# Attention with key/value, x and null transposes moved to the bank of the value products, on one core

## The chip, the core and the metric

The program runs on one core of a Trainium2 chip. The metric is the device time of one execution in microseconds (us); lower is better. The five engines are named as in the profile: PE (TensorE, matrix products and transposes; PEld is its loading of weights), DVE (VectorE), ACT (ScalarE), POOL (GpSimd) and SP (which here only starts DMAs).

## What is computed

A residual block of causal attention with 16 heads that share one key and one value head, on x of shape (16, 512, 512); one extra "null" key and value stand in front of the row, and the bias depends on the distance of two positions:

```python
xn = ln(x, g_norm)
q = (xn @ Wq).reshape(b, n, HEADS, DIM_HEAD).transpose(0, 2, 1, 3)
kv = xn @ Wkv
k, v = (kv[..., :DIM_HEAD], kv[..., DIM_HEAD:])
k = jnp.concatenate([nk, k], axis=1)
v = jnp.concatenate([nv, v], axis=1)
q = l2norm(q) * q_scale
k = l2norm(k) * k_scale
sim = jnp.einsum('bhid,bjd->bhij', q, k) * SCALE + attn_bias   # causal, masked
attn = jax.nn.softmax(sim, axis=-1)
out = jnp.einsum('bhij,bjd->bhid', attn, v)
out = out.transpose(0, 2, 1, 3).reshape(b, n, HEADS * DIM_HEAD)
return x + ln(out @ Wout, g_out)
```

## The kernel before

A tile is 128 rows of one batch element: 64 tiles, four to a batch element, j = 0 to 3. The rows of tile j see 128(j+1) keys, so n = 128, 256, 384 or 512 columns of scores. Everything is float32; a product of two matrices is made of three products of high and low halves (`three`, L310: lines L312, L313, L314).

Each engine has one written-out program: `run` (L194) walks tiles t, and in each the steps h = 0 to 15, and calls the engine's `step`. Engines meet by semaphores only; `need` is a wait for one. So the order of an engine's instructions is fixed by the text and by the table of step numbers in L52 to L60. Step h of tile t does for head h of the tile:

- PE: scores of head h (L419, L420) into one of three banks; it waits until DVE has finished with that bank three heads ago (`biased`).
- DVE: adds the bias, takes the row's maximum (L701). ACT: the exponential (L525). In every fourth step ACT, DVE (den, rden, L715, L717) and POOL (null_p L763, probs L767) normalise four heads.
- PE: transposes the probabilities of head h-8 (L386) into one of two banks; heads from 8 on belong to the tile before. ACT copies the even heads out (L469), DVE the odd ones (L639); the next transpose into that bank waits for the copy.
- At steps 0 and 8, PE multiplies eight transposed heads with v (L401) into the bank `o_bank`; ACT and DVE take it out as oT_h (L505) and oT_l.

Between these lie the pieces for the neighbouring tiles, placed by the table. For the tile after (U): transposes of x (L325, step 1), key/value product (L334, KV_AT 4), queries in two halves of four chunks each (L345, Q_AT), their copies, squares (ACT L491, L493) and sums (DVE L643, L647), the reciprocal norms (POOL L756), the normalised queries q_norm in four parts (POOL L777, NORM_AT), their transposes (PE L361, QT_AT) and high and low halves (ACT q_hh L499, DVE q_l L625 by `lo_half` L221). For the tile before (O): the transpose of the null weights (L330), the output product in eight chunks (L371, OUT_AT, closed by L376), its layer norm (DVE L684 to L691, FINISH_AT), and y (L725, Y_AT). The parts share two banks: m1 holds x transposes, key/value, query half 0 and the output; m0 holds the null transpose, query half 1, the key transpose (L351) and the query transposes.

Of the kernel before, what the change touches and what calls it, by code (L numbers as in the profile page):

```python
# [22 lines left out]
def cond_attention_kernel(nc, x, cond, mask, g_norm, wq, wkv, q_scale, k_scale, null_bias,  # L23
                          w0, b0, g0, w1, b1, g1, w2, b2, wout, g_out, table_dram, out):
    f32, f32r, u8 = mybir.dt.float32, mybir.dt.float32r, mybir.dt.uint8
    ALU = mybir.AluOpType
# [3 lines left out]
    P = 128  # L30
# [21 lines left out]
    X_AT, KV_AT, NULL_AT, KT_AT = 1, 4, 6, 11  # L52
    Q_AT = ((5, 5, 6, 6), (8, 8, 8, 9))
    Q_DONE = (6, 9)
    OUT_AT, OUT_DONE = (9, 10, 10, 11, 12, 12, 13, 14), 14
    FINISH_AT, Z_AT, Y_AT = 15, 15, 19

    NORM_AT, NORM_TILE = (10, 11, 14, 2), (1, 1, 1, 0)
    QT_AT, QT_TILE = (13, 15, 2, 4), (1, 1, 0, 0)
    STATS_AT, X_NORM_AT = 6, 8  # L60
# [5 lines left out]
    with ctx:  # L66
# [209 lines left out]
        def _(pe):  # L276
# [39 lines left out]
            def piece(b, j, h):  # L316
# [4 lines left out]
                if h == X_AT and up:  # L321
                    need(pe, x_norm_done, U + 1)
                    need(pe, z_done, U - 2)
                    for c in range(DC):
                        last = nc.tensor.transpose(m1[:, c * P:(c + 1) * P], x_norm[:, c * P:(c + 1) * P], ident[:])  # L325
                    last.then_inc(xT_made, 1)
                if h == NULL_AT and down:
                    need(pe, null_p_done, 4 * O + 4)
                    need(pe, qTl_ready, min(4 * U, 4 * TILES))
                    nc.tensor.transpose(m0[0:96, 0:P], null_p[:, oj % 2].rearrange("p a h -> p (a h)"), ident[:]).then_inc(null_pT_made, 1)  # L330
                if h == KV_AT and up:
                    need(pe, xTl_ready, U + 1)
                    for c in range(DC):
                        last = three(m1[:, 0:KVN], xT_h[:, c, :], xT_l[:, c, :], wk_h[:, c, :], wk_l[:, c, :], c == 0, c == DC - 1)  # L334
                    last.then_inc(kv_made, 1)
                for half, bank in ((0, m1), (1, m0)):
                    for c in range(DC):
                        if h == Q_AT[half][c] and up:
                            if c == 0 and half:
                                need(pe, qTl_ready, 4 * U)  # L340
                                need(pe, null_pT_ready, U - 1)
                            elif c == 0:
                                need(pe, kv_copied, U + 1)
                            cols = slice(half * HALF, (half + 1) * HALF)
                            last = three(bank[:], xT_h[:, c, :], xT_l[:, c, :], wq_h[:, c, cols], wq_l[:, c, cols], c == 0, c == DC - 1)  # L345
                            if c == DC - 1:
                                last.then_inc(q_made[half], 1)
                if h == KT_AT and up:
# [14 lines left out]
                for p in range(PAIRS):  # L363
                    if h == OUT_AT[p] and down:
                        if p == 0 and up:
                            need(pe, norm2_done[0], U + 1)
                        elif p == 0:
                            need(pe, null_pT_ready, O + 1)
                        if p % 4 == 0:
                            need(pe, oTl_ready, 2 * O + p // 4 + 1)  # L370
                        last = three(m1[:], oT_h[:, p, :], oT_l[:, p, :], wo_h[:, p, :], wo_l[:, p, :], p == 0, False)  # L371
                        if p % 4 == 3:
                            last.then_inc(oT_used, 1)
                        if p == PAIRS - 1:
                            need(pe, null_pT_ready, O + 1)
                            nc.tensor.matmul(m1[:], null_pT[:], null_w[:], start=False, stop=True).then_inc(out_made, 1)  # L376

            def step(b, j, h):
# [13 lines left out]
                if there and hh % GROUP == GROUP - 1:  # L392
# [5 lines left out]
                    need(pe, oTl_ready, 2 * T + g)  # L398
                    for k in range(jj + 1):
# [26 lines left out]
        def _(act):  # L426
# [35 lines left out]
            def step(b, j, h):  # L462
# [9 lines left out]
                if up and h == X_AT:  # L472
                    need(act, xT_made, U + 1)
                    nc.scalar.activation(xT_h[:].rearrange("p c n -> p (c n)"), m1[:], ACT.Copy).then_inc(xTh_ready, 1)
                if real(b, j, -1) and h == NULL_AT:
# [3 lines left out]
                    nc.scalar.activation(null_pT[:], m0[0:96, 0:P], ACT.Copy).then_inc(null_pT_hi, 1)  # L479
                if up and h == KV_AT:  # L480
                    need(act, kv_made, U + 1)
                    need(act, v_copied, U - 1)
                    nc.scalar.activation(kv[:, uj % 2, :], m1[:, 0:KVN], ACT.Copy).then_inc(kv_copied, 1)  # L483
                    need(act, kv_copied, U + 1)
                    nc.scalar.activation(k_squares[:], kv[:, uj % 2, 0:DH], ACT.Square,
                                         accum_out=norm2[:, uj % 2, H:H + 1]).then_inc(k_sq, 1)
                for half, bank in ((0, m1), (1, m0)):
                    if up and h == Q_DONE[half]:
# [47 lines left out]
        def _(dve):  # L536
# [73 lines left out]
            def step(b, j, h):  # L610
                up, (ub, uj) = real(b, j, 1), where(b, j, 1)
                U = tile_of(ub, uj)
                if real(b, j, -1) and h == NULL_AT + 1:
                    ob, oj = where(b, j, -1)
                    need(dve, null_pT_hi, tile_of(ob, oj) + 1)
                    lo_half(nc.vector, null_pT[32:64, :], m0[32:64, 0:P], null_pT[32:64, :]).then_inc(null_pT_ready, 1)
                if up and h == X_AT + 1:
                    need(dve, xTh_ready, U + 1)
# [213 lines left out]
```

## Time and profile before

| | us |
|---|---|
| three runs, median (lowest, highest) | 2176.81 (2176.75, 2177.94) |
| the profiled execution | 2176.93 |
| its span, first to last instruction | 2175.1 |
| PE busy | 1999.5 |
| DVE busy | 1681.6 |
| ACT busy | 1299.6 |
| POOL busy | 1288.2 |

The profiled execution is 1.8 us longer than its span, and 0.1 us from the median. The granted clock of PE is 0.987 of full speed over the span. "Busy" of PE is modelled: a transpose is shown with 0.27 us, though the next one may start 0.11 us after it.

### The profile page before, as it was taken

How to read it: one execution, taken by the hardware profiler on the slowest of the kernel's cores; microseconds unless marked ns; L12 is line 12 of the kernel's file. 1: busy time of each engine (PE TensorE's matmuls, PEld its weight loads, DVE VectorE, ACT ScalarE, POOL GpSimd, SP SyncE). 2: the span in 40 equal slices, each digit the busy share in tenths (PEclk: the TensorE clock that was granted, in tenths of full speed). 3: DMA queues.
4: the chain of work that ended last, by engine and by line, in shares of the span. 5: the costliest groups of instructions: out<-in, count | busy, mean ns of one | idle time of the engine just before them, and what ended most of it. 6: DMA issues, size and time to landing. Idle time of an engine off the chain costs nothing.

```text
span 2175.1 us, 38994 instructions
## 1 busy us (share of the span) xinstructions
PE 1999.5 (92%) x11288; PEld 1492.8 (69%) x11288; DVE 1681.6 (77%) x5007; ACT 1299.6 (60%) x3965; POOL 1288.2 (59%) x1550
## 2 busy tenths in 40 slices
PE   4589999999999999999999999999999999999997
PEld 1377777777677677777767767777777777776775
DVE  6577787887778787787877778788777878877775
ACT  3266565666666566665666666566666656666664
POOL 0166566566566666566665656666565655665663
PEclk9689999999999999999999999999999999999999
DMA  4200000000000000000000000000000000000000
GB/s 138 94 1 22 20 11 21 21 12 21 21 13 18 22 20 12 20 22 11 20 22 14 18 20 17 15 21 12 20 22 21 11 22 21 12 20 22 11 16 15
DMA packets 28400, 48.56 MB, mean 22 GB/s; under 512 B 4368, under 2 KB 6928, under 8 KB 28192
## 3 DMA queue, kind: packets, MB, share of 16 engines
q1 hardware_dynamic: 28192, 46.07, 6.7%
q8 instruction: 96, 1.57, 0.3%
q14 instruction: 112, 0.92, 0.1%
HBM read 29.24 MB, written 16.82 MB: 21 GB/s over the span
## 4 chain that ended last, share of the span: by engine, by line
PE 53%; issue 15%; POOL 13%; DVE 12%; ACT 4%; DMA 2%; SPq 1%; DVEq 0%; ACTq 0%; POOLq 0%
PE bank L312 9%; PE bank L401 9%; PE bank L313 8%; PE bank L314 8%; POOL probs L767 8%; PE bank L386 6%; DVE probs L701 4%; PE bank L419 4%; PE bank L420 4%; PE bank L361 2%; DVE probs L639 2%; POOL rnorm L756 2%; DMA x_in<-in_x 1%; POOL q_norm L777 1%; ACT probs L525 1%
## 5 line engine op out<-in xcount | busy, mean ns | idle before, releaser
L525 ACT ACTIVATE probs<-probs,neg_max 128x512 f32<-128x512 f32 (+3 forms) x1024 | 575.3, 562 | 597.8 <-DVE neg_max L701 594.3
L701 DVE CUSTOM_DVE_ANT_0 probs<-bank,bias,neg_null_s 128x512 f32<-128x512 f32 (+3 forms) x1024 | 559.1, 546 | 317.8 <-PE bank L420 277.7
L767 POOL TENSOR_TENSOR probs<-probs,rden 128x1024 f32<-128x1024 f32 (+3 forms) x512 | 634.5, 1260 | 0.0
L386 PE MATMUL bank<-ident,probs 128*128 128x128 f32 x2560 | 455.6, 276 | 63.0 <-ACT probs L469 49.0
L386 PEld LDWEIGHTS bank<-ident,probs 128*128 128x128 f32 x2560 | 316.0, 141 | 135.3 <-POOL probs L767 51.5
L763 POOL TENSOR_TENSOR null_p<-null_e,rden 128x12 f32<-128x12 f32 x256 | 53.6, 209 | 592.9 <-DVE rden L717 592.9
L469 ACT ACTIVATE probs<-bank 128x512 f32<-128x512 f32 (+3 forms) x512 | 215.0, 420 | 159.0 <-PE bank L401 154.4
L401 PE MATMUL bank<-probs,v 128*64 128x512 f32 x1280 | 303.8, 604 | 1.4 <-issue 1.4
L419 PE MATMUL bank<-k_hl,q_hh 128*128 128x256 f32 (+2 forms) x768 | 293.6, 383 | 0.0
L756 POOL TENSOR_TENSOR rnorm<-norm2c,neg_half 128x8 f32<-128x8 f32 x128 | 210.9, 1648 | 110.4 <-DVE norm2c L647 108.7
L777 POOL TENSOR_TENSOR q_norm<-q_raw,rnorm 128x512 f32<-128x512 f32 x256 | 266.3, 1040 | 0.1
L312 PE MATMUL bank<-wq_h,xT_h 128*128 128x512 f32 x512 | 227.2, 444 | 37.6 <-ACT kv L483 24.4
L420 PE MATMUL bank<-k_hm,q_l 128*128 128x256 f32 (+2 forms) x768 | 259.8, 338 | 0.0
L639 DVE COPY probs<-bank 128x512 f32<-128x512 f32 (+3 forms) x512 | 245.9, 480 | 3.3 <-PE bank L386 1.0
L312 PE MATMUL bank<-wo_h,oT_h 128*128 128x512 f32 x512 | 228.5, 446 | 0.0
L221 DVE TENSOR_TENSOR q_l<-bank,q_hh 64x512 fp32r<-64x512 f32 x256 | 174.0, 680 | 60.5 <-ACT q_hh L499 60.4
L419 PEld LDWEIGHTS bank<-k_hl,q_hh 128*128 128x128 f32 x768 | 145.6, 190 | 94.8 <-issue 78.7
L313 PE MATMUL bank<-wq_l,xT_h 128*128 128x512 f32 x512 | 204.7, 400 | 0.0
L314 PE MATMUL bank<-wq_h,xT_l 128*128 128x512 f32 x512 | 203.8, 398 | 0.0
L314 PE MATMUL bank<-wo_h,oT_l 128*128 128x512 f32 x512 | 201.3, 393 | 0.0
L313 PE MATMUL bank<-wo_l,oT_h 128*128 128x512 f32 x512 | 201.1, 393 | 0.0
L525 ACT ACTIVATION_READ_ACCUMULATOR probs<-probs,neg_max 128x1 f32 x1024 | 192.7, 188 | 0.0
(128 smaller groups left out, 3587.1 us busy)
## 6 DMA issues: line engine op xcount, KB each, us to landing
x_in<-in_x SPq DMA_DIRECT2D x64, 256.0 KB, 2.9
out<-y SPq DMA_DIRECT2D x64, 256.0 KB, 3.2
bias<-bias_table SPq DMA_DIRECT2D x4, 1024.0 KB, 11.0
probs<-in_L_cond_Wq SPq DMA_DIRECT2D x1, 2048.0 KB, 13.3
probs<-in_L_cond_Wout SPq DMA_DIRECT2D x1, 2048.0 KB, 14.9
bias<-in_L_cond_w SPq DMA_DIRECT2D x1, 1024.0 KB, 8.8
mask_u<-in_mask_BxS_bf SPq DMA_DIRECT2D x16, 64.0 KB, 3.2
bias<-in_L_cond_b SPq DMA_DIRECT2D x2, 256.0 KB, 6.2
```

The lines of the kernel that those rows point to most:

```text
L312: nc.tensor.matmul(dst, a_h, b_h, start=first, stop=False)
L313: nc.tensor.matmul(dst, a_h, b_l, start=False, stop=False)
L314: return nc.tensor.matmul(dst, a_l, b_h, start=False, stop=last)
L386: last = nc.tensor.transpose(pT_bank[hh % 2][:, k * P:(k + 1) * P], probs[:, s % TR, k * P:(k + 1) * P], ident[:])
L401: last = nc.tensor.matmul(o_bank[i * DH:(i + 1) * DH, :], v[:, k, :], probs[:, TR + i:TR + PR:2, k * P:(k + 1) * P], start=(k == 0), stop= ...
L419: nc.tensor.matmul(bank[:, 0:n], q_hh[:, h, :], hl, start=True, stop=False)
L420: nc.tensor.matmul(bank[:, 0:n], q_l1[:, h, :], hm, start=False, stop=True).then_inc(scores_made, 1)
L525: nc.scalar.activation(probs[:, (T * H + e) % TR, 0:n], probs[:, (T * H + e) % TR, 0:n], ACT.Exp, bias=neg_max[:, ej % 2, e:e + 1], scale= ...
L639: nc.vector.tensor_copy(probs[:, TR + hh % PR, 0:n], pT_bank[1][:, 0:n]).then_inc(pT_odd, 1)
L701: nc.vector.tensor_tensor_reduce(out=probs[:, (T * H + h) % TR, 0:n], in0=score_bank[(j * H + h) % SR][:, 0:n], in1=bias[:, h, 0:n][:, ::- ...
L767: nc.gpsimd.tensor_tensor(probs[:, at:at + 2, 0:n], probs[:, at:at + 2, 0:n], rden[:, qj % 2, lo:lo + 2].unsqueeze(2).to_broadcast([P, 2, ...
L777: nc.gpsimd.tensor_tensor(q_norm[:, slot, :, :], heads.unsqueeze(2).to_broadcast([P, 4, 2, DH]), rnorm[:, vj % 2, 4 * i:4 * i + 4].unsquee ...
```

## The change

The transposes of x, the key/value product and the null transpose go from m1 and m0 into `o_bank`, between the products with v; x and key/value are made for the tile after next. The wait of query half 0 is for the transposed x and for m1 (no longer for the key/value copy), that of half 1 loses the null transpose; the two products with v get one wait each instead (null transpose, key/value copy). The tables put queries, output chunks, layer norm and y at other steps, and on POOL q_norm stands in front of the scaling of the same step. ACT's copies read `o_bank` in the same way and are left out here.

```diff
-    X_AT, KV_AT, NULL_AT, KT_AT = 1, 4, 6, 11
-    Q_AT = ((5, 5, 6, 6), (8, 8, 8, 9))
-    Q_DONE = (6, 9)
-    OUT_AT, OUT_DONE = (9, 10, 10, 11, 12, 12, 13, 14), 14
-    FINISH_AT, Z_AT, Y_AT = 15, 15, 19
-
-    NORM_AT, NORM_TILE = (10, 11, 14, 2), (1, 1, 1, 0)
-    QT_AT, QT_TILE = (13, 15, 2, 4), (1, 1, 0, 0)
-    STATS_AT, X_NORM_AT = 6, 8
+    STATS_AT, X_NORM_AT, X_AT, KV_AT = 6, 10, 11, 14
+    Q_AT = ((1, 1, 2, 2), (5, 5, 6, 7))
+    Q_COPY_AT, Q_SUM_AT = (3, 7), (5, 8)
+    NULL_AT, KNORM_AT, KT_AT = 4, 7, 10
+    OUT_AT, OUT_DONE = (6, 7, 9, 9, 10, 11, 12, 13), 13
+    FINISH_AT, Z_AT, Y_AT = 14, 14, 18
+
+    NORM_AT, NORM_TILE = (7, 7, 12, 0), (1, 1, 1, 0)
+    QT_AT, QT_TILE = (12, 15, 1, 2), (1, 1, 0, 0)
...
                 for half, bank in ((0, m1), (1, m0)):
                     for c in range(DC):
                         if h == Q_AT[half][c] and up:
                             if c == 0 and half:
                                 need(pe, qTl_ready, 4 * U)
-                                need(pe, null_pT_ready, U - 1)
                             elif c == 0:
-                                need(pe, kv_copied, U + 1)
+                                need(pe, xTl_ready, U + 1)
+                                need(pe, z_done, U - 2)
...
+                nxt, L = real(b, j, 2), tile_of(*where(b, j, 2))
+                if h == X_AT and nxt:
+                    need(pe, x_norm_done, L + 1)
+                    need(pe, oTl_ready, 2 * (L - 2))
+                    for c in range(DC):
+                        last = nc.tensor.transpose(o_bank[:, c * P:(c + 1) * P], x_norm[:, c * P:(c + 1) * P], ident[:])
+                    last.then_inc(xT_made, 1)
+                if h == NULL_AT and down:
+                    need(pe, null_p_done, 4 * O + 4)
+                    need(pe, oTl_ready, 2 * O + 1)
+                    nc.tensor.transpose(o_bank[0:96, 0:P], null_p[:, oj % 2].rearrange("p a h -> p (a h)"), ident[:]).then_inc(null_pT_made, 1)
+                if h == KV_AT and nxt:
+                    need(pe, xTl_ready, L + 1)
+                    for c in range(DC):
+                        last = three(o_bank[:, 0:KVN], xT_h[:, c, :], xT_l[:, c, :], wk_h[:, c, :], wk_l[:, c, :], c == 0, c == DC - 1)
+                    last.then_inc(kv_made, 1)
...
                     need(pe, oTl_ready, 2 * T + g)
+                    if g:
+                        need(pe, null_pT_ready, T + 1)
+                    elif real(bb, jj, 2):
+                        need(pe, kv_copied, T + 3)
...
-                if real(b, j, -1) and h == NULL_AT + 1:
+                if real(b, j, -1) and h == NULL_AT + 2:
...
-                    if up and h == Q_DONE[half] + 1:
+                    if up and h == Q_SUM_AT[half]:
...
-                if up and h == KV_AT + 2:
+                if up and h == 0:
                     need(dve, k_sq, U + 1)
...
-                if up and h == KV_AT + 5:
+                if up and h == KNORM_AT:
                     need(dve, k_rnorm_done, U + 1)
...
                 for half in range(2):
-                    if up and h == Q_DONE[half] + 2:
+                    if up and h == Q_SUM_AT[half] + 1:
...
+                for i in range(4):
+                    if h == NORM_AT[i] and real(b, j, NORM_TILE[i]):
...
+                        need(pool, rnorm_done, 2 * V + i // 2 + 1)
+                        need(pool, qT_made, 4 * V + i - 1)
...
                 qb, qj, qh, there = head_at(b, j, h, 1)
                 if there and h % QUAD == 0:
...
-                for i in range(4):
-                    if h == NORM_AT[i] and real(b, j, NORM_TILE[i]):
...
-                if up and h == KV_AT + 2:
+                if up and h == 1:
                     need(pool, k_norm2c_done, U + 1)
```

Line numbers in the changed kernel are some lines higher: L386 becomes L387, L401 L406, L419 L424, L361 L376, L330 L357, L701 L708, L639 L646, L725 L732, L684 L691, L643 L650, L656 L663.

PE, up to the queries of step 5, in a tile of 384 columns. Names: ident,probs is a transpose of probabilities, wk the key/value product, q_hh the scores. Before, from the transpose of step 3:

```order
L386 MATMUL bank<-ident,probs 128x128 [waits pT_odd,scaled]
...
L419 MATMUL bank<-k_hl,q_hh 128x384 [waits biased]
...
L386 MATMUL bank<-ident,probs 128x128 [waits pT_even,scaled]
...
L312 MATMUL bank<-wk_h,xT_h 128x144 [waits xTl_ready]
...
L361 MATMUL bank<-ident,q_norm 128x128 [waits qTl_ready,q_norm_done]
...
L419 MATMUL bank<-k_hl,q_hh 128x384 [waits biased,qTl_ready]
...
L386 MATMUL bank<-ident,probs 128x128 [waits pT_odd,scaled]
...
L312 MATMUL bank<-wq_h,xT_h 128x512 [waits kv_copied]
```

and of the change, from the transpose of step 2:

```order
L387 MATMUL bank<-ident,probs 128x128 [waits pT_even,scaled]
...
L312 MATMUL bank<-wq_h,xT_h 128x512
...
L376 MATMUL bank<-ident,q_norm 128x128 [waits qTl_ready,q_norm_done]
...
L424 MATMUL bank<-k_hl,q_hh 128x384 [waits biased]
...
L387 MATMUL bank<-ident,probs 128x128 [waits pT_odd,scaled]
...
L387 MATMUL bank<-ident,probs 128x128 [waits pT_even,scaled]
...
L357 MATMUL bank<-ident,null_p 96x128 [waits oTl_ready,null_p_done]
L424 MATMUL bank<-k_hl,q_hh 128x384 [waits biased,qTl_ready]
...
L387 MATMUL bank<-ident,probs 128x128 [waits pT_odd,scaled]
...
L312 MATMUL bank<-wq_h,xT_h 128x512 [waits qTl_ready]
```

The key/value product and the query transpose of step 4 are gone from here; half 0 of the queries and the last query transpose stand in step 2 instead, and steps 3 and 4 hold little but scores and transposes of probabilities.

DVE, steps 2 and 3 of the same tile (the row with neg_max<- or neg_max in its name is the bias and maximum; q_l the low half of a query transpose; y the residual output). Before:

```order
L701 ISA probs,neg_max<-bank,bias,neg_null_s 128x384 [waits pT_made,scores_made]
...
L221 TENSOR_TENSOR q_l<-bank,q_hh 64x512 [waits qTh_ready]
L639 COPY probs<-bank 128x256 [waits pv_made,pT_made]
L701 ISA probs,neg_max<-bank,bias,neg_null_s 128x384 [waits pT_made,scores_made]
...
L708 TENSOR_TENSOR null_d<-neg_max,neg_null_s 128x4 [waits biased]
L725 SCALAR_TENSOR_TENSOR y<-y,o_rs,x_in 128x512 [waits o_rs_done,z_done]
```

and of the change:

```order
L708 ISA probs,neg_max<-bank,bias,neg_null_s 128x384 [waits pT_made,scores_made]
...
L732 SCALAR_TENSOR_TENSOR y<-y,o_rs,x_in 128x512 [waits o_rs_done,z_done]
L221 TENSOR_TENSOR q_l<-bank,q_hh 64x512 [waits qTh_ready]
L646 COPY probs<-bank 128x256 [waits pv_made,pT_made]
L708 ISA probs,neg_max<-bank,bias,neg_null_s 128x384 [waits pT_made,scores_made]
...
L715 TENSOR_TENSOR null_d<-neg_max,neg_null_s 128x4 [waits biased]
```

y and the last q_l now stand in front of the copy of the odd head in step 3; the low half of x is gone from step 2.

DVE, the end of the tile, from step 13. Before:

```order
L221 TENSOR_TENSOR q_l<-bank,q_hh 64x512 [waits qTh_ready]
L701 ISA probs,neg_max<-bank,bias,neg_null_s 128x384 [waits pT_made,scores_made]
...
L639 COPY probs<-bank 128x384 [waits pv_made,pT_made]
L684 BN_STATS o_st<-bank 128x6 [waits out_made]
L686 BN_AGGR o_mv<-o_st 128x2 [waits o_st_done]
L688 TENSOR_SCALAR o_ve<-o_mv 128x1 [waits o_mv_done]
L691 SCALAR_TENSOR_TENSOR y<-bank,o_mv,g_out_b 128x512 [waits y_stored1]
L701 ISA probs,neg_max<-bank,bias,neg_null_s 128x384 [waits pT_made,scores_made]
```

and of the change:

```order
L221 TENSOR_TENSOR q_l<-bank,q_hh 64x512 [waits qTh_ready]
L646 COPY probs<-bank 128x384 [waits pv_made,pT_made]
L708 ISA probs,neg_max<-bank,bias,neg_null_s 128x384 [waits pT_made,scores_made]
...
L691 BN_STATS o_st<-bank 128x6 [waits out_made]
L693 BN_AGGR o_mv<-o_st 128x2 [waits o_st_done]
L695 TENSOR_SCALAR o_ve<-o_mv 128x1 [waits o_mv_done]
L698 SCALAR_TENSOR_TENSOR y<-bank,o_mv,g_out_b 128x512 [waits y_stored1]
L708 ISA probs,neg_max<-bank,bias,neg_null_s 128x384 [waits pT_made,scores_made]
...
L646 COPY probs<-bank 128x384 [waits pv_made,pT_made]
```

The copy of the odd head of step 15 (the last COPY row) stood in front of the layer norm of the output (o_st, o_mv, o_ve, y), and now stands behind it.

## Rows read from the trace of the kernel before

**Rows 1.** The page, busy time of each engine (share, instructions).
```profile
PE 1999.5 (92%) x11288; PEld 1492.8 (69%) x11288; DVE 1681.6 (77%) x5007; ACT 1299.6 (60%) x3965; POOL 1288.2 (59%) x1550
```

**Rows 2.** Groups by line: busy us, mean ns; idle us before, with releasers.
```profile
L386 PE MATMUL bank<-ident,probs 128*128 128x128 f32 x2560 | 455.6, 276 | 63.0 <-ACT probs L469 49.0 <-POOL probs L767 7.4 <-DVE probs L639 4.8
...
L312 PE MATMUL bank<-wq_h,xT_h 128*128 128x512 f32 x512 | 227.2, 444 | 37.6 <-ACT kv L483 24.4 <-DVE null_pT L221 11.6
...
L361 PE MATMUL bank<-ident,q_norm 128*128 128x128 f32 x1024 | 159.7, 280 | 11.9 <-POOL q_norm L777 8.8 <-DVE k_hl L221 0.7 <-DVE q_l L221 0.4
```

**Rows 3.** Waits, whole run: engine, line, awaited; us in total, times, longest.
```profile
PEld bank L386 <- POOL probs L767: 51.5, 65, 1.4
...
PE bank L386 <- ACT probs L469: 49.0, 81, 0.9
```

**Rows 4.** Timeline of PE, steps 4 and 5 of a 512-column tile: start, us, instruction.
```profile
1096.59 0.52 PE L386 MATMUL bank<-ident,probs 128*128 128x128 f32 x3 [0.91 <-ACT probs L469]
1096.86 0.31 PE L312 MATMUL bank<-wk_h,xT_h 128*128 128x144 f32 x1
...
1098.24 0.62 PE L361 MATMUL bank<-ident,q_norm 128*128 128x128 f32 x4
...
1100.33 0.51 PE L312 MATMUL bank<-wq_h,xT_h 128*128 128x512 f32 x1 [0.68 <-ACT kv L483]
...
1100.91 0.40 PE L314 MATMUL bank<-wq_h,xT_l 128*128 128x512 f32 x1
```

**Rows 5.** Timeline of PE, scores of steps 6 and 7, 512-column tile.
```profile
1104.14 0.39 PE L419 MATMUL bank<-k_hl,q_hh 128*128 128x512 f32 x1
...
1104.85 0.48 PE L419 MATMUL bank<-k_hl,q_hh 128*128 128x512 f32 x1
```

**Rows 6.** The same of a 128-column tile.
```profile
1012.04 0.22 PE L419 MATMUL bank<-k_first,q_hh 128*128 128x128 f32 x1
...
1012.59 0.31 PE L419 MATMUL bank<-k_first,q_hh 128*128 128x128 f32 x1
```

**Rows 7.** Timeline of DVE, steps 3 and 6 of the 512-column tile.
```profile
1096.96 0.68 DVE L221 TENSOR_TENSOR q_l<-bank,q_hh 64x512 fp32r<-64x512 f32 x1 [0.48 <-ACT q_hh L499]
1097.57 0.54 DVE L639 COPY probs<-bank 128x384 f32<-128x384 f32 x1
1098.03 0.73 DVE L701 CUSTOM_DVE_ANT_0 probs<-bank,bias,neg_null_s 128x512 f32<-128x512 f32 x1
...
1098.89 0.75 DVE L725 SCALAR_TENSOR_TENSOR y<-y,o_rs,x_in 128x512 f32<-128x512 f32 x1
...
1104.80 0.75 DVE L701 CUSTOM_DVE_ANT_0 probs<-bank,bias,neg_null_s 128x512 f32<-128x512 f32 x1 [0.48 <-PE bank L420]
```

**Rows 8.** Timeline of DVE, steps 14 and 15 of the 128-column tile.
```profile
1028.79 0.35 DVE L701 CUSTOM_DVE_ANT_0 probs<-bank,bias,neg_null_s 128x128 f32<-128x128 f32 x1 [0.29 <-PE bank L420]
...
1029.07 0.29 DVE L639 COPY probs<-bank 128x128 f32<-128x128 f32 x1
1029.27 0.69 DVE L684 BATCH_NORM_STATS2 o_st<-bank 128x6 f32<-128x512 f32 x1
...
1030.94 0.34 DVE L701 CUSTOM_DVE_ANT_0 probs<-bank,bias,neg_null_s 128x128 f32<-128x128 f32 x1
```

**Rows 9.** Timeline of PE, scores of steps 13 to 15 of the 128-column tile.
```profile
1027.17 0.22 PE L419 MATMUL bank<-k_first,q_hh 128*128 128x128 f32 x1
...
1028.41 0.22 PE L419 MATMUL bank<-k_first,q_hh 128*128 128x128 f32 x1
...
1029.08 0.31 PE L419 MATMUL bank<-k_first,q_hh 128*128 128x128 f32 x1
```

**Rows 10.** Timelines of DVE and POOL where the key norm meets the scaling.
```profile
1113.92 1.20 DVE L656 SCALAR_TENSOR_TENSOR k_norm<-kv,rnorm,qk_scale 128x128 f32<-128x128 f32 x1
...
1113.08 3.79 POOL L767 TENSOR_TENSOR probs<-probs,rden 128x1024 f32<-128x1024 f32 x2
```

**Rows 11.** Groups by line on POOL: q_norm.
```profile
L777 POOL TENSOR_TENSOR q_norm<-q_raw,rnorm 128x512 f32<-128x512 f32 x256 | 266.3, 1040 | 0.1
```

More of the change, by code:

```diff
@@ L320, in piece @@
                 O = tile_of(ob, oj)
[L321 to L335, printed above, removed]
                 for half, bank in ((0, m1), (1, m0)):
@@ L347, in piece @@
                                 last.then_inc(q_made[half], 1)
+                for p in range(PAIRS):
+                    if h == OUT_AT[p] and down:
+                        if p == 0 and up:
+                            need(pe, norm2_done[0], U + 1)
+                        elif p == 0:
+                            need(pe, null_pT_ready, O + 1)
+                        if p % 4 == 0:
+                            need(pe, oTl_ready, 2 * O + p // 4 + 1)
+                        last = three(m1[:], oT_h[:, p, :], oT_l[:, p, :], wo_h[:, p, :], wo_l[:, p, :], p == 0, False)
+                        if p % 4 == 3:
+                            last.then_inc(oT_used, 1)
+                        if p == PAIRS - 1:
+                            need(pe, null_pT_ready, O + 1)
+                            nc.tensor.matmul(m1[:], null_pT[:], null_w[:], start=False, stop=True).then_inc(out_made, 1)
+                nxt, L = real(b, j, 2), tile_of(*where(b, j, 2))
[14 more added lines that the diff above has]
+                    last.then_inc(kv_made, 1)
                 if h == KT_AT and up:
@@ L362, in piece @@
                         last.then_inc(qT_made, 1)
[L363 to L376, printed above, removed]
             def step(b, j, h):
@@ L471, in step @@
                 U = tile_of(ub, uj)
-                if up and h == X_AT:
-                    need(act, xT_made, U + 1)
-                    nc.scalar.activation(xT_h[:].rearrange("p c n -> p (c n)"), m1[:], ACT.Copy).then_inc(xTh_ready, 1)
+                nxt, (lb, lj) = real(b, j, 2), where(b, j, 2)
+                L = tile_of(lb, lj)
+                if nxt and h == X_AT:
+                    need(act, xT_made, L + 1)
+                    nc.scalar.activation(xT_h[:].rearrange("p c n -> p (c n)"), o_bank[:], ACT.Copy).then_inc(xTh_ready, 1)
                 if real(b, j, -1) and h == NULL_AT:
@@ L478, in step @@
                     need(act, out_made, tile_of(ob, oj))
[L479 to L486, printed above, removed]
+                    nc.scalar.activation(null_pT[:], o_bank[0:96, 0:P], ACT.Copy).then_inc(null_pT_hi, 1)
+                if nxt and h == KV_AT:
+                    need(act, kv_made, L + 1)
+                    need(act, v_copied, L - 1)
+                    nc.scalar.activation(kv[:, lj % 2, :], o_bank[:, 0:KVN], ACT.Copy).then_inc(kv_copied, 1)
+                    need(act, kv_copied, L + 1)
+                    nc.scalar.activation(k_squares[:], kv[:, lj % 2, 0:DH], ACT.Square,
+                                         accum_out=norm2[:, lj % 2, H:H + 1]).then_inc(k_sq, 1)
                 for half, bank in ((0, m1), (1, m0)):
-                    if up and h == Q_DONE[half]:
+                    if up and h == Q_COPY_AT[half]:
                         need(act, q_made[half], U + 1)
@@ L788, in step @@
                     nc.gpsimd.tensor_copy(v[:, j, :], kv[:, j % 2, DH:2 * DH]).then_inc(v_copied, 1)
-                if up and h == Q_DONE[1] + 2:
+                if up and h == Q_SUM_AT[1] + 1:
                     need(pool, kv_copied, U + 1)
```

24 lines of the change are left out of this document (11 added, 13 removed).

## The prediction

> **What bounds the kernel now.** Read the busy times first: PE is busy 1999.5 us of 2175.1, the others 1288 to 1682 [rows 1]. So PE sets the time, and what a new order can win is the time in which PE stands. The groups by line say where that is: in front of the transposes of probabilities (63.0 us idle), the query products (37.6) and the query transposes (11.9) [rows 2]. The waits say for whom: for POOL's scaling in 65 places, and for ACT's copies of transposed heads in 81, in 64 tiles [rows 3]; the query products wait for ACT's copy of key/value and for DVE's null transpose [rows 2]. The timeline of one tile shows both kinds, 0.91 us at step 4 and 0.68 us at step 5 [rows 4].
>
> The idle column understates a stall: it starts at the modelled end of the matmul before. A transpose lasts 276 ns on average [rows 2], yet three of them and the next product's start lie 0.27 us apart in all, 0.09 each [rows 4]. So each wait costs PE some 0.2 us more than its idle time. With about 3.5 waits a tile (two kinds alone come 65 and 81 times in 64 tiles [rows 3]) the hidden part is 64 x 3.5 x 0.2 = 45 us, and all of it 63.0 + 37.6 + 11.9 + 45 = 158 us.
>
> **What the change removes.** I count with steps of a tile. Key/value and x leave steps 4 and 1, so half 0 of the queries no longer stands behind ACT's key/value copy, and half 1 no longer behind the null transpose: the 37.6 us go, with their hidden part. Query chunks fill steps 1 and 2, about 1.4 us each (six matmuls of 512 columns; three starts lie 0.34 and 0.24 us apart, [rows 4]), so the transposes of step 4 come about 2.4 us later after the end of the tile before, and POOL's scaling and ACT's copy of step 2, late now by 0.9 us [rows 4], are in time. The early q_norm parts (steps 7 and 12) leave no wait at the query transposes. I take all 158 us as removed.
>
> PE's own work stays: no matmul is added or taken away. The query and output groups lie in 10 steps of a tile instead of 9; entering a group after transposes costs about 0.1 us (the first two products of a group start 0.34 us apart, the next 0.24, [rows 4]), 64 x 0.1 = 6 us. Each product with v gets one more wait; their price is bounded by nothing and by 0.05 us (half the gap of 0.1 us that separates neighbouring transposes), 0 to 6 us; I take 3.
>
> SP's loads of x and stores of y go by y, one step earlier, and are on no path here. ACT issues the same copies at other steps; its share of 60% [rows 1] covers that. Steps 1 to 4 lose the x and key/value copies, so its query copies come a little earlier there, which the next part uses.
>
> **What it adds, first place: step 5.** PE's transpose of step 5 waits for DVE's copy of the odd head of step 3. The order of DVE above shows what now stands before it: the bias of step 2, y, q_l, then the copy. Between, PE has only the two short steps 3 and 4. From the start of the scores of step 2:
> - 512 columns, DVE: scores to bias 0.66 [rows 5, 7], and 0.09 more since a transpose stands before; bias 0.67 and y 0.67 (0.75 each, less the 0.08 by which the next overlaps); q_l 0.61 and the copy 0.46 by the starts; 0.2 until PE wakes (a copy ends at 98.11, PE's next start is 98.24, [rows 4, 7]; rounded up). Sum 3.36. PE: two bare steps of 0.71 [rows 5], the null transpose 0.11, the next scores 0.5: 2.03. Stall 1.33 us.
> - 128 columns, DVE: 0.38 [rows 8, 9] + 0.09, bias 0.27, y 0.67, q_l 0.61, a copy of 512 columns 0.59 (0.46 and 0.13 more per 128 columns, from 0.46 against 0.20 in [rows 7, 8]), 0.2: 2.81. PE: two steps of 0.55 [rows 6], 0.11, 0.26: 1.47. Stall 1.34 us.
>
> The sizes between are no better (their bare steps shrink as fast). 64 x 1.35 = 86 us. Today this wait totals 4.8 us [rows 2].
>
> **Second place: the first product with v.** At step 0 PE multiplies heads 0 to 7, and waits for DVE's copy of the odd head of step 15. The layer norm of the output stood behind that copy and now stands before it: 1.67 us from o_st to the next bias [rows 8]. In the tile of 128 columns, from the scores of step 12, DVE: 0.47 to the bias, 0.27, den and rden 0.4 (an estimate: two short operations, each taken as the copy's 0.20), q_l 0.61, copy 0.20, bias 0.27, layer norm 1.67, bias 0.27, copy 0.20, wake 0.2: 4.56. One thing comes on top: POOL's q_norm of step 12 takes 1.04 us [rows 11] from the end of the query transpose, just before the scores of step 12, and den reads two operands from SBUF; [rows 10] show a DVE operation of this kind ending at 1115.12, 0.14 us after POOL's first scaling has ended (1113.08 and half of 3.79), 1.20 us after its start. So den is held until about 1.5 instead of 0.85: 0.55 us, sum 5.1. PE has step 13 with 1.24 [rows 9], step 14 with key/value 1.38 [rows 4] and a score at full pace, 0.2 (its busy time in [rows 9]), step 15 with 0.67 [rows 9], and 0.28 to the product, a transpose's time [rows 2]: 3.78. Stall 1.3 us. At 512 columns PE's four steps are longer by 0.6 each (0.71 + 0.11 against 0.2), DVE's chain by 0.37, three biases of 0.4 and two copies of 0.4, less the 0.55 of den: 0.6 more for PE, so 0.7 us. The mean, 1.0 us, 64 times: 64 us.
>
> The Trainium skill, page "SBUF — State Buffer", section "Who interferes with whom", says that a DVE instruction with two SBUF inputs contends with a GpSimd instruction that reads SBUF, and that whichever comes second blocks until the first ends. The trace agrees where a scaling runs [rows 10]; it speaks against moving q_norm forward. Without that rule the second place would cost about 15 us less, and the sum would be about 2160 us.
>
> **The ends.** In the last tile two chunks of the output (1.4 us) move in front of the last product with v, and at the start the first queries stand behind no key/value copy and POOL's first norms come earlier: -5 us by estimate, between 0 and -8.
>
> **Sum.** The profiled execution took 2176.9 us, 0.1 from the median of the runs. 2176.9 - 158 + 86 + 64 + 6 + 3 - 5 = 2174 us. The waits change place rather than go. A measurement of this kernel can tell about 0.2%, or 4.4 us, from no change.
>
> **Rivals.**
> 1. *One of the two new waits is not there.* Both rest on DVE's order, and each term is a difference of two sums of 2 to 5 us. For it: DVE is busy only 77% [rows 1], and hardly anyone waits for its copies today. Against: the two orders above are fixed by the text. Without the one 2174 - 86 = 2088, without the other 2110 us; faster.
> 2. *The port decides at step 7, slower.* Two parts of q_norm run there back to back, 2 x 1.04 us [rows 11], and k_norm and null_d, both with two SBUF operands, stand in the same step of DVE. If POOL is first, k_norm is held up to 0.9 us, as now in [rows 10], and null_d up to 1.04. The sum of query half 1, the low half of the outputs and the fifth output chunk (step 10) queue behind. In the tiles of 512 columns the product with v of step 8 covers it: it grows with the tile's keys. In the smaller ones it doesn't, and the wait decides from about 0.5 us of delay on. At up to 1.9 us (0.9 + 1.04) in the 32 tiles of 256 and 384 columns: up to 61 us, 30 at the middle: 2204 us. For it: DVE is late in just these tiles. Against: POOL has its reciprocal power to do first, so k_norm may slip past.
> 3. *The wait of step 4 does not go,* since q_norm stands in front of the last scaling at step 0 and takes 1.04 us [rows 11]: the 51.5 us of [rows 3] stay, 2225 us. Against: its inputs are ready at step 15, and POOL is busy 59% of the time [rows 1].
>
> **How the numbers follow.** The forecast, waits exchanged, has 0.45; its own range is 2150 to 2195, by the uncertainty of 0.3 us in each stall (64 x 0.3 = 19). About 0.17 of it lies below 2172.4, 0.18 within 0.2%, 0.10 above. Rival 1 has 0.26, rival 2 0.21, rival 3 0.08. Faster 0.17 + 0.26 = 0.43, same 0.18, slower 0.10 + 0.21 + 0.08 = 0.39. The range for 8 in 10 reaches from the dearer half of rival 1, 2105, to the middle of rival 2, 2208.
>
> **What would show it.** Right: the waits for the key/value copy, the null transpose and the scaling are gone from the list; the wait of the transposes for DVE's copy (4.8 us now, [rows 2]) has 50 to 90 us and falls on step 5; the products with v, which now wait for nobody but their own queue, wait for DVE's copy with 40 to 70 us. Wrong: either of these under 20 us (rival 1), a wait of the output chunks for oT_l and a k_norm over 1 us (rival 2), or scaling still in the list (rival 3).

## The result, and the profile after

Faster: 2142.32 us median (2141.09 to 2145.63, four runs) against 2176.78 us; ratio 0.9844, 95% interval 0.9827 to 0.9861, so 34 us. The forecast was 2174 us. The granted clock of PE was 0.987 in the profiled execution before and 0.990 in that of the changed kernel; five runs of the kernel before that were granted 0.990 took 2174.0 to 2174.6 us, so 2 to 3 us of the 34 go with the clock.

The profiled execution of the changed kernel took 2143.06 us. First its busy times (the page):

```profile
PE 1960.3 (92%) x11288; PEld 1485.3 (69%) x11288; DVE 1672.8 (78%) x5007; ACT 1315.0 (61%) x3965; POOL 1299.3 (61%) x1550
```

The matmuls are as many as before [rows 1]. Then the groups by line on PE (transposes of probabilities, products with v, query products, query transposes; columns as in [rows 2]):

```profile
L387 PE MATMUL bank<-ident,probs 128*128 128x128 f32 x2560 | 453.8, 275 | 76.0 <-DVE probs L646 72.0 <-ACT probs L474 4.0
L406 PE MATMUL bank<-probs,v 128*64 128x512 f32 x1280 | 302.9, 600 | 39.4 <-issue 37.4
L312 PE MATMUL bank<-wq_h,xT_h 128*128 128x512 f32 x512 | 229.8, 449 | 0.8 <-DVE q_l L221 0.8
...
L376 PE MATMUL bank<-ident,q_norm 128*128 128x128 f32 x1024 | 154.8, 274 | 2.1 <-DVE q_l L221 2.1
```

Against [rows 2], the 37.6 us in front of the query products and the 11.9 in front of the query transposes are gone, and so are nearly all waits of the transposes for the scaling and for ACT's copies. Two others stand there: 72.0 us for DVE's copy of odd heads, and 39.4 us in front of the products with v, which the profile puts down to "issue".

The first, at step 5 of a tile of 256 columns, in the timelines of PE and of DVE:

```profile
892.36 0.27 PE L387 MATMUL bank<-ident,probs 128*128 128x128 f32 x1
892.38 0.36 PE L424 MATMUL bank<-k_hl,q_hh 128*128 128x256 f32 x1
...
892.71 0.27 PE L387 MATMUL bank<-ident,probs 128*128 128x128 f32 x1
892.82 0.27 PE L357 MATMUL bank<-ident,null_p 128*96 128x128 f32 x1
...
894.65 0.30 PE L387 MATMUL bank<-ident,probs 128*128 128x128 f32 x1 [1.33 <-DVE probs L646]
```
```profile
892.56 0.48 DVE L708 CUSTOM_DVE_ANT_0 probs<-bank,bias,neg_null_s 128x256 f32<-128x256 f32 x1 [1.10 <-PE bank L425]
...
892.97 0.75 DVE L732 SCALAR_TENSOR_TENSOR y<-y,o_rs,x_in 128x512 f32<-128x512 f32 x1
893.63 0.68 DVE L221 TENSOR_TENSOR q_l<-bank,q_hh 64x512 fp32r<-64x512 f32 x1
894.23 0.27 DVE L646 COPY probs<-bank 128x128 f32<-128x128 f32 x1
```

PE goes through its bare steps 3 and 4 (892.36 to 893.04) in under a microsecond, while DVE does the bias of step 2, y and q_l before the copy that PE wants: the order that the prediction read.

The second, at the end of a tile of 128 columns, on PE, DVE and POOL:

```profile
885.57 0.30 PE L387 MATMUL bank<-ident,probs 128*128 128x128 f32 x1
886.63 1.08 PE L406 MATMUL bank<-probs,v 128*64 128x512 f32 x4 [0.76 <-issue]
```
```profile
882.42 0.72 DVE L722 TENSOR_TENSOR den<-sums,null_e 128x4 f32<-128x4 f32 x1
...
884.31 0.69 DVE L691 BATCH_NORM_STATS2 o_st<-bank 128x6 f32<-128x512 f32 x1
...
886.24 0.28 DVE L646 COPY probs<-bank 128x128 f32<-128x128 f32 x1
```
```profile
882.07 1.04 POOL L772 TENSOR_TENSOR q_norm<-q_raw,rnorm 128x512 f32<-128x512 f32 x1 [1.06 <-PE bank L376]
```

The product starts 0.11 us after DVE's copy ends, so that copy is what it waits for, whatever "issue" says. The layer norm (o_st and what follows) stands before the copy, and den ends at 883.14, 0.03 us after q_norm: it was held.

**A ledger of waits.** Idle time starts at a modelled end, so I also measured from start to start: for each place (tile size, step, kinds of two neighbouring matmuls) the time between the two starts, less about the least (3rd percentile) that the same two kinds take anywhere in that run. Only places above 0.1 us count, and the starts inside a product with v and between the two matmuls of a score, alike in both kernels, are left out; the 13 middle batch elements are scaled to 16. In us:

| place | before | changed |
|---|---|---|
| transposes of probabilities, steps 2 to 4 | 80 | 0 |
| query products, steps 5 and 8 | 72 | 0 |
| query and x transposes | 16 | 0 |
| transposes of probabilities, step 5 | 0 | 82 |
| first product with v, step 0 | 0 | 39 |
| steps 8 and 10 | 0 | 12 |
| sum (before the parts were rounded) | 168 | 132 |

The difference, 36 us, is the gain of 34 to within 2. The ledger shows that the old waits are gone, not which move took each away: no run puts the key/value product, the transposes of x or the null transpose back alone.

### The profile page after: what moved, and what is told of

Its sections match the earlier page's. It is cut to its first block, busy times and chain, and to the rows that moved or that the text cites. A ratio compares the mean times of both kernels' runs of the same rounds, so it can differ in the third digit from the quotient of the medians.

```text
span 2141.3 us, 39058 instructions
## 1 busy us (share of the span) xinstructions
PE 1960.3 (92%) x11288; PEld 1485.3 (69%) x11288; DVE 1672.8 (78%) x5007; ACT 1315.0 (61%) x3965; POOL 1299.3 (61%) x1550
## 4 chain that ended last, share of the span: by engine, by line
PE 86%; DVE 6%; issue 5%; DMA 1%; SPq 1%; ACT 1%; DVEq 0%; POOL 0%; ACTq 0%
PE bank L406 14%; PE bank L312 12%; PE bank L313 12%; PE bank L387 12%; PE bank L314 12%; PE bank L424 7%; PE bank L425 7%; PE bank L376 5%; DVE q_l L221 2%; PE bank L352 1%; DVE probs L646 1%; DVE y L732 1%; DMA probs<-in_L_cond_Wout 1%; PE bank L346 1%; DMA x_in<-in_x 1%
## 5 line engine op out<-in xcount | busy, mean ns | idle before, releaser
L708 DVE CUSTOM_DVE_ANT_0 probs<-bank,bias,neg_null_s 128x512 f32<-128x512 f32 (+3 forms) x1024 | 558.7, 546 | 322.6 <-PE bank L425 220.1
L387 PE MATMUL bank<-ident,probs 128*128 128x128 f32 x2560 | 453.8, 275 | 76.0 <-DVE probs L646 72.0
L387 PEld LDWEIGHTS bank<-ident,probs 128*128 128x128 f32 x2560 | 318.7, 141 | 134.8 <-issue 91.8
L406 PE MATMUL bank<-probs,v 128*64 128x512 f32 x1280 | 302.9, 600 | 39.4 <-issue 37.4
L424 PE MATMUL bank<-k_hl,q_hh 128*128 128x256 f32 (+2 forms) x768 | 302.6, 394 | 0.0
L646 DVE COPY probs<-bank 128x512 f32<-128x512 f32 (+3 forms) x512 | 245.6, 480 | 2.6 <-PE bank L387 2.3
L763 POOL TENSOR_TENSOR rnorm<-norm2c,neg_half 128x8 f32<-128x8 f32 x128 | 217.0, 1695 | 7.0 <-DVE norm2c L654 5.4
L424 PEld LDWEIGHTS bank<-k_hl,q_hh 128*128 128x128 f32 x768 | 145.1, 189 | 92.8 <-issue 77.9
L406 PEld LDWEIGHTS bank<-probs,v 128*64 128x64 f32 x1280 | 91.6, 136 | 164.8 <-issue 162.9
L506 ACT ACTIVATE q_hh<-bank 128x512 fp32r<-128x512 f32 x256 | 151.2, 590 | 82.6 <-PE bank L376 80.8
```

The lines of the kernel that those rows point to most:

```text
L387: last = nc.tensor.transpose(pT_bank[hh % 2][:, k * P:(k + 1) * P], probs[:, s % TR, k * P:(k + 1) * P], ident[:])
L406: last = nc.tensor.matmul(o_bank[i * DH:(i + 1) * DH, :], v[:, k, :], probs[:, TR + i:TR + PR:2, k * P:(k + 1) * P], start=(k == 0), stop= ...
L424: nc.tensor.matmul(bank[:, 0:n], q_hh[:, h, :], hl, start=True, stop=False)
L646: nc.vector.tensor_copy(probs[:, TR + hh % PR, 0:n], pT_bank[1][:, 0:n]).then_inc(pT_odd, 1)
L708: nc.vector.tensor_tensor_reduce(out=probs[:, (T * H + h) % TR, 0:n], in0=score_bank[(j * H + h) % SR][:, 0:n], in1=bias[:, h, 0:n][:, ::- ...
```

## Experiments

Two theories. **A**: the wait is the sum of what stands before the copy on DVE; take something out, and PE gains that. **B** (later D): DVE has no slack after it, so PE's wait moves on to the next thing it wants from DVE. Every run changes the order of the changed kernel, and nothing else. The ratios are to the kernel before; gains and losses in the text are against the change.

**y one step later** (Y_AT)

```diff
-    FINISH_AT, Z_AT, Y_AT = 14, 14, 18
+    FINISH_AT, Z_AT, Y_AT = 14, 14, 19
```

> y one step later (step 3), so behind the copy of the odd head of step 3 on DVE; nothing else. Theory A (the wait of PE at step 5 is the sum of what stands before that copy): the copy comes 0.67 us earlier, 64 x 0.67 = 43 us, 2142 - 43 = 2099 us, and the wait of the transposes for DVE's copy (72 us idle) falls to about 30. Rival B (DVE has as much to do before the next place where PE meets it, so the wait only moves on): 2142 us, and a new wait of PE for DVE at step 6 or 7 (bias or copy) of about 40 us.

2133.31 us (ratio to the kernel before 0.9802, 95% interval 0.9787 to 0.9817): 9 us, not 43. Its waits, and two groups by line, one of PE and one of DVE:

```profile
PE bank L387 <- DVE probs L646: 33.3, 65, 1.2
```
```profile
L312 PE MATMUL bank<-wo_h,oT_h 128*128 128x512 f32 x512 | 234.0, 457 | 9.4 <-DVE oT_l L221 7.0 <-DVE null_pT L221 2.0
```
```profile
L663 DVE SCALAR_TENSOR_TENSOR k_norm<-kv,rnorm,qk_scale 128x128 f32<-128x128 f32 x64 | 44.0, 688 | 0.0
```

The wait at step 5 fell as A says, from 82 to 42 us in the ledger. But 10 us came up at step 6, and steps 8 and 10 rose from 12 to 30. k_norm went from a mean of 356 ns to 688: later on DVE, it met POOL's q_norm. B is nearer.

**q_l behind the copy**: the block that makes q_l in DVE's step moves behind the one that copies the odd head.

> The low half of the queries (q_l) behind the copy of the odd head in DVE's steps 3 and 13 instead of in front of it. Theory A: 0.61 us earlier at step 5 in every tile, 64 x 0.61 = 39 us, 2103 us. Rival B: 2142 us; also possible is that the scores of step 12, the next user of this q_l, or the second query half of step 5, which waits for it, become late: then a wait of L312 for q_l of 10 us or more stands in the list.

2132.46 us (0.9799, 0.9785 to 0.9814): 10 us, not 39. The wait for the copy fell to 34.3 us (in the ledger from 82 to 44), but 25 us of the ledger now stand in front of the second query half of step 5, which needs that q_l (the list of waits shows 3.9 of them, where the expectation asked for 10), and 20 instead of 12 at steps 8 and 10. So two different pieces in front of the same copy are worth some 10 us each of the 40 by which each brings it forward.

**The layer norm at step 15**

```diff
-    FINISH_AT, Z_AT, Y_AT = 14, 14, 18
+    FINISH_AT, Z_AT, Y_AT = 15, 15, 18
```

> The layer norm of the output back at step 15, behind the copy of the odd head. Theory A (the wait of the first product with v is the layer norm in front of that copy): the 37 us of idle time in front of the products with v go, and some of their hidden part: 2100 to 2105 us. Rival B (what stood behind is late instead): the first query half at step 1 waits for DVE to have emptied the bank, the layer norm then ends about 1.7 us after the copy while PE has the product with v (1 to 2.5 us) and one score: 2120 to 2142 us and a wait of L312 for y in the list.

2115.10 us (0.9718, 0.9701 to 0.9734): 27 us. The products with v:

```profile
L406 PE MATMUL bank<-probs,v 128*64 128x512 f32 x1280 | 302.9, 602 | 5.4 <-issue 4.7
```

The wait is all but gone, so without the layer norm in front of the copy it does not arise. The rival had a part, and the time is 10 us above what A asked for: after the tile of 128 columns PE's steps 1 and 2 cost about 0.35 and 0.3 us more than before.

**POOL's third q_norm at step 13**

```diff
-    NORM_AT, NORM_TILE = (7, 7, 12, 0), (1, 1, 1, 0)
+    NORM_AT, NORM_TILE = (7, 7, 13, 0), (1, 1, 1, 0)
```

> POOL's third part of the normalised queries at step 13, so behind the scaling of step 12, as it was before the change. Theory A (q_norm in front of the scaling holds den, which reads two operands of SBUF: 719 ns in tiles of 128 columns, 514 ns in tiles of 256, 157 alone): den falls to 160 ns everywhere, the first product with v waits 0.56 and 0.36 us less in 16 tiles each, 15 us, 2127 us. Rival B (the hold is covered, or the scaling in front of q_norm makes the third query transpose at step 1 late): 2142 us or more, with den at 160 ns all the same.

2131.05 us (0.9793, 0.9778 to 0.9808): 11 us of 15. Groups by line, den in the changed kernel and in this one:

```profile
L722 DVE TENSOR_TENSOR den<-sums,null_e 128x4 f32<-128x4 f32 x256 | 55.5, 217 | 8.5 <-ACT null_e L537 2.3
```
```profile
L722 DVE TENSOR_TENSOR den<-sums,null_e 128x4 f32<-128x4 f32 x256 | 40.6, 159 | 8.5 <-ACT null_e L537 2.3
```

The 15 us of den are what the prediction had set for this hold, and they go when q_norm stands behind the scaling. PE gains less, since after the tiles of 256 columns only half of the hold reached it: in the ledger step 0 falls from 39 to 27 us, 0.85 to 0.29 after the tile of 128 columns and 0.75 to 0.57 after that of 256. And not all of it leaves DVE. The null_d of step 15, which also has two SBUF operands, now runs into the q_norm of step 0 (one of them ends at 881.39 in this run, 0.02 us after that q_norm). All null_d together took 52.7 us in the changed kernel, 206 ns on average, and here:

```profile
L715 DVE TENSOR_TENSOR null_d<-neg_max,neg_null_s 128x4 f32<-128x4 f32 x256 | 84.8, 331 | 8.9
```

That is 32 us more of DVE, twice what den gave back, and no place of PE in the ledger grows by it.

**One query chunk at step 3, alone and with the last two**

```diff
-    Q_AT = ((1, 1, 2, 2), (5, 5, 6, 7))
+    Q_AT = ((1, 1, 2, 3), (5, 5, 6, 7))
```

> The last chunk of query half 0 on PE goes from step 2 to step 3; DVE's order is untouched. Theory C (DVE has no slack from step 3 to step 8, since the scores of step 2 reach it late, behind two query chunks, and PE's steps 3 and 4 are bare; moving y or q_l within DVE gained 9 and 10 us only): the scores of step 2 come 1.4 us earlier, DVE begins the dense stretch 1.4 us earlier, and the wait at step 5 (1.3 us in each tile) goes without reappearing: 60 to 86 us, 2056 to 2082 us, the wait of the transposes for DVE's copy under 20 us. Rival D (DVE's work is the bound there wherever PE's chunk stands): as for the other two, about 2130 us, with waits for oT_l, for DVE's copy at step 8 or for the query sums in its place.

> Three together: the last chunk of query half 0 at step 3, the layer norm at step 15, POOL's third q_norm at step 13. If they are independent (theory C): the sum of the gains, 27 + 11 + 60 to 86, less some 5 because the last two share a wait: 2023 to 2050 us. Rival D: about 2095 us.

2136.25 us (0.9819, 0.9805 to 0.9834) and 2110.59 us (0.9701, 0.9685 to 0.9717). Both miss what theory C asked for. The first lies near the number of D (2130), but D's waits, at steps 6 to 10, did not come. Its waits are:

```profile
PE bank L376 <- DVE q_l L221: 28.0, 64, 2.1
PE bank L387 <- DVE probs L646: 27.5, 64, 1.2
```

The wait at step 5 halved without coming back at steps 6 to 10, but a new one stands in every tile: with one chunk instead of two between the third query transpose (step 1) and the fourth (step 2), the fourth waits for the q_l of the third. That bank is the second chain here: transpose, ACT's copy, DVE's low half, next transpose. In the ledger it has 36 us, and step 5 keeps 37 of its 82.

**POOL's scaling in front again**: q_norm's block moves behind the scaling in POOL's step, as before the change.

> On POOL the scaling of a step in front of q_norm again, everything else as changed. It touches steps 0 and 12. Theory A (the front place at step 0 is needed, since the last query transpose now stands at step 2): q_norm of step 0 ends behind the scaling, 1.8 us too late for PE in tiles of 128 columns (behind the long scaling of 512), 0.4 in 384, 1.0 in 512, 0 in 256, 16 x 3.2 = 51 us dearer, less 11 us as for the third part at step 13: 2182 us and a wait of L376 for q_norm. Rival (the place hardly matters): 2131 us.

2188.31 us (1.0061, 1.0046 to 1.0076), against 2182 expected by A. Its waits:

```profile
PE bank L376 <- POOL q_norm L784: 47.6, 47, 3.8
```

So this part of the change carries the rest: without it the gain is gone, in the ledger by 54 us at step 2, because the last query transpose now stands at step 2. The front place pays at step 0 and costs at step 12.

**y later, and the statistics of x out of step 6**

```diff
-    STATS_AT, X_NORM_AT, X_AT, KV_AT = 6, 10, 11, 14
+    STATS_AT, X_NORM_AT, X_AT, KV_AT = 9, 11, 12, 14
...
-    FINISH_AT, Z_AT, Y_AT = 14, 14, 18
+    FINISH_AT, Z_AT, Y_AT = 14, 14, 19
```

> y at step 3 as in the first run, and besides the statistics of x from step 6 to 9, its norm from 10 to 11 and the transposes of x from 11 to 12: DVE loses some 1.0 us of work in step 6. Theory C/D (DVE is the bound from step 3 to 8): what y's move did not bring (34 of 43 us) comes now, at least half of it: 2099 to 2116 us, and the waits for oT_l and for DVE's copy at step 8 shrink. Rival (the waits there are not from DVE's load, or the key/value product at step 14 now waits for the low half of x): 2133 us or more.

2258.76 us (1.0383, 1.0367 to 1.0398), the dearest of all. Groups by line:

```profile
L352 PE MATMUL bank<-ident,x_norm 128*128 128x128 f32 x256 | 43.4, 293 | 94.4 <-DVE x_norm L686 94.4
```

The ledger has nothing left at step 8, and step 10 fell from 0.8 to 0.2 us in the tile of 256 columns: the waits there were DVE's load of step 6. But DVE now waits 70.8 us for POOL's reciprocal root of x, which at step 10 stands behind the scaling of step 8 and the reciprocal power of step 9, and PE for DVE; 13.6 us more stand in front of the key/value product for the low half of x, as the rival had it. I had moved the producer and not looked at the queue on POOL. As a test of time the run decides nothing.

**y one step earlier**

```diff
-    FINISH_AT, Z_AT, Y_AT = 14, 14, 18
+    FINISH_AT, Z_AT, Y_AT = 14, 14, 17
```

> y one step earlier than in the change (step 1 instead of 2); nothing else. It leaves the place in front of the copy as in the first run, but goes to DVE's idle time before the scores of step 2 (1.1 to 1.4 us there) instead of the dense stretch from step 3 on. Theory D' (DVE has no slack from step 3 to 8, but has before): the whole 0.67 us a tile is gained, 43 us, 2099 us, with no new waits at steps 8 and 10; against 2133 us with the same y one step later. Rival (the copy's place in the order does not set the end, something else in steps 5 to 10 does): about 2133 us again.

2163.99 us (0.9944, 0.9929 to 0.9959): 22 us slower than the change, neither theory's number. Its waits:

```profile
PE bank L376 <- DVE q_l L221: 38.9, 48, 4.0
PE bank L387 <- DVE probs L646: 33.2, 65, 1.2
```

The step 5 wait is that of the first run to 0.1 us. In the ledger 46 us stand at step 2. But y now stands before the q_l of step 2, on which the fourth query transpose waits. Beside POOL's scaling y itself took up to 2.06 us (988 ns on average, 748 in the change), 15 us in sum (64 x 0.24); the run does not separate this from y's place in the order. Where y kept its 747 ns (in the tile of 256 columns), the transpose still waited 0.59 us. So DVE's idle time at step 1 was slack of the second chain.

**Three and five edits with the early y**

> y at step 1, the layer norm at step 15 and POOL's third q_norm at step 13 together. Independent gains: 43 + 27 + some 6 (the last two share a wait): 2066 us. If y at step 1 delays the layer norm's bank or the first query half's wait for it: 2090 us or more.

> As the run before, and the last chunk of query half 0 and the last query transpose both at step 3 (the chunk alone at step 3 only moved the wait: the transpose in step 2 then waited for q_l of the one before). The remaining 0.65 us at step 5 go if DVE gets the scores of step 2 earlier: 64 x 0.65 = 42 us, 2025 us. Rival: the last q_l, now at step 4, makes the second query half of step 5 wait, in the tiles of 256 columns above all: 2050 to 2070 us and a wait of L312 for q_l.

2145.86 us (0.9861, 0.9846 to 0.9876) and 2171.29 us (0.9973, 0.9963 to 0.9982). The first time is one that its rival allowed (2090 us or more), though not for the reason given there. With the layer norm at step 15 as well, the fourth query transpose waits 53.5 us for q_l in the first. In the second the transpose itself goes to step 3 (QT_AT 12, 15, 1, 3), and the wait for the copy is all but gone (2.9 us); the second query half, which takes the same bank at step 5, waits instead:

```profile
PE bank L312 <- DVE q_l L221: 88.5, 63, 1.8
```

That is the wait that the rival named, though the time lies 100 us above the rival's range. The granted clock was 0.980 here, 0.990 in the change; what part of the time that has is open.

**Four edits meant for both chains**: layer norm at 15, third q_norm at 13, q_l behind the copy, and

```diff
-    Q_AT = ((1, 1, 2, 2), (5, 5, 6, 7))
+    Q_AT = ((1, 2, 2, 3), (5, 5, 6, 7))
```

> Layer norm at step 15, third q_norm at step 13, query half 0 on PE at steps 1, 2, 2, 3 (so two chunks, not one, stand between the third and the fourth query transpose), and q_l behind the copy of the odd head. Reading so far: with one chunk at step 3 the wait at step 5 halved (1.3 to 0.65 us), and the query transpose of step 2 waited 0.3 to 1.0 us for the q_l before it, because only one chunk lay between the two; y one step earlier made the same wait. If that chain (query transpose, ACT, q_l, next query transpose) and the copy are the two limits of steps 1 to 5, both waits go against the run with three edits (2111 us): 16 x (2.7 + 2.3) = 80 us, 2031 us, some of it coming back at the second query half for q_l: 2031 to 2065 us. If DVE is full from step 3 to step 8 whatever PE does, the wait appears at steps 6 to 10: 2090 to 2111 us.

2088.98 us (0.9594, 0.9578 to 0.9610): 90 us better than the kernel before and some 53 better than the change. Neither expectation has it: it lies 24 us above the range of the two limits and 1 us below that of a full DVE. Groups by line:

```profile
L387 PE MATMUL bank<-ident,probs 128*128 128x128 f32 x2560 | 455.1, 276 | 7.0 <-ACT probs L474 4.0 <-DVE probs L639 2.4
L406 PE MATMUL bank<-probs,v 128*64 128x512 f32 x1280 | 302.9, 602 | 10.7 <-issue 10.5
...
L376 PE MATMUL bank<-ident,q_norm 128*128 128x128 f32 x1024 | 157.2, 277 | 19.1 <-DVE q_l L221 17.0
```

The ledger has 79 us, 53 less than the changed kernel, which is the whole gain. What is left lies at steps 1 and 2 (32 us, 28 of it the query transposes), at step 5 (25, mostly the second query half) and at steps 8 and 10 (21). Alone, the four edits brought 27, 11, 10 and 6 us (the last with one chunk, not two, between the transposes), 54 in sum. So the four together are worth their sum and no more; against the run with three edits they bring 22 us, where 46 to 80 were expected.

## Why the prediction came out as it did

- **What bounds it, and the waits removed: right.** 158 us were taken as removed; the ledger has 168 before, and none of these waits in the changed kernel. The hidden part of a wait was there: 168 less the 112.5 of [rows 2] is 56, the text had 45.
- **First place, step 5: right.** 86 us forecast, 82 measured; 1.34 us forecast in the tile of 128 columns and 1.18 measured, 1.33 and 1.14 in 512. The timelines show the very order of the sum. One reading in it was wrong: the 0.2 us until PE wakes came from a query transpose at 1098.24 that waits for no copy [rows 4]. The size held even so: from the copy's start to PE's it is 0.42 us here (894.23 to 894.65), 0.2 and 0.2 in the sum.
- **Second place, step 0: the step that failed, by its size.** The mechanism is there (the run with the layer norm at 15 takes it away), but 64 us were forecast and the ledger has 39; the list was to show 40 to 70 us and shows 39.4. It is 0.85 us in place of 1.3 after the tile of 128 columns, 0.20 in place of 0.7 after 512. From the scores of step 12 (881.68) the product started 4.95 us later, the sum had 5.1 for DVE; PE, which the sum had at 3.78, needs about 4.1 (to 885.57, and the 0.2 us that a product with v follows a transpose where nothing waits). On PE the largest part is the last: from the scores of step 15 (885.32) to the product it is 0.45, the sum had 0.28. On DVE it is den and rden, 0.84 (882.42 to 883.26) in place of 0.95. So the stall, a difference of two sums of four to five microseconds, was set too long by both, and the 0.7 after 512 columns was worked out from it. This makes 25 of the 32 us by which the forecast was too high.
- **Not foreseen as part of the sum:** 12 us at steps 8 and 10, from DVE's load, and 10 us more removed than counted; that these two nearly cancel is luck. The group entries, the second waits and the ends, 4 us in sum, are inside what the ledger leaves over.
- **The hold of den: right for DVE, too dear for PE.** den, with two SBUF operands, took up to 719 ns beside q_norm in the tiles of 128 columns, up to 514 in those of 256, and 157 undisturbed: 15 us of DVE (16 x 0.56 + 16 x 0.36), of which PE lost 11. The rule on the shared port, from the Trainium skill, "SBUF — State Buffer", "Who interferes with whom", was borne out there. It was not for POOL's reciprocal power (rnorm, about 1.65 us, which reads SBUF too): in 111 places of the kernel before, null_d ran wholly inside one and took 161 to 164 ns, no more than alone. There the measurement decides: that POOL reads SBUF was not enough to hold DVE.
- **Rival 1** (one wait absent) did not come about, though the time lies 8 us below the forecast's own range, on that side. Faster had the largest chance, 0.43, but 0.26 of it came from this rival; the forecast itself gave 0.17, so that the likeliest sign came true is in part luck. **Rival 2** had the sign wrong for k_norm: two q_norms at step 7 were to catch it, but it went from 750 ns on average to 356. It slipped past, as the rival's own "against" had it, and now starts just before them, as the timelines of DVE and POOL show in the same tile of 256 columns:

```profile
899.88 0.34 DVE L663 SCALAR_TENSOR_TENSOR k_norm<-kv,rnorm,qk_scale 128x128 f32<-128x128 f32 x1
```
```profile
900.02 2.10 POOL L772 TENSOR_TENSOR q_norm<-q_raw,rnorm 128x512 f32<-128x512 f32 x2
```

The collision is one delay away: with y later it is back (688 ns). The null_d of that step was held, but for a third of a microsecond (0.48 us from 900.66, 0.16 undisturbed), not for 1.04. **Rival 3** did not happen either: of the 51.5 us of waits for the scaling 2.7 are left.

## What to carry over

When a wait is removed, write down what stands between producer and consumer on both engines in the new order; that sum found the place and the size of the larger new wait here to 5%. What it cannot give is the worth of moving one piece: with DVE nearly without slack for several steps, bringing a copy forward by 40 us in all paid 10, and other moves ran into a second chain, that of the bank (transpose, copy, low half, next transpose). The best version is the sum of its parts; no run shows that arranging them together is worth more. Waits add up well: the ledger from start to start explained the time of the change and of the best version to 2 us, and that of the other runs to 7, but for the one with the statistics of x moved. There it shows 25 of 116 us, because the wait for x_norm stands in every tile (1.46 us at least, 0.23 from start to start in the change) and so enters the least that the ledger takes off. The list of waits, with 94.4 us, shows it.

## Unexpected

Moving work one step to where an engine idles cost 22 us (y at step 1): idle time of DVE was the slack of a chain through PE and ACT. Up to 15 us of them can be y's own longer time beside POOL's scaling.

x_norm, a DVE operation with one large SBUF operand and two columns of scalars, took 545 to 550 ns in all 64 tiles before, and 541 to 1736 in the changed kernel, where it stands at step 10. The Trainium skill, "SBUF — State Buffer", "Who interferes with whom", says that such an operation can, if its operands meet certain conditions, enter a mode in which it uses the ports that it shares with GpSimd; that agrees, but no run here separates it. The waits of PE and of its weight loads for it come to 13 us in all.
